# A sequence tower on one core: embedding and first convolution in two halves of 64 sequences, experts' norm in rounded parts

## The edit

1. The table rows are gathered with token pairs on partitions: 25 gathers of 128 rows fill 32 blocks of 100 pairs (16 sequences, both positions of a pair); the rows on partitions 100 to 127 are moved by DMA into seven further blocks. The norm is made there on VectorE (`bn_stats` and Newton steps) and applied by ScalarE, which writes `region`; the turns, products and stores of the embedding are gone. The weights of its norm are folded into the first filter.
2. The first 64 sequences are finished in `phase_embed`; the other 64 are gathered and normalised inside `phase_ffn` of the first layer, which also holds the first convolution, in two halves: the batch (64 sequences) is stationary, the Toeplitz rows (200 columns) move, and the result is copied and turned back. The Toeplitz blocks are loaded once for each half, in five slots where there were two.
3. The second convolution keeps its form, with three products a channel for four, unrolled, with five slots.
4. The experts' two norm products take a high and a low rounded (fp32r) part each. GpSimd makes both parts of the stream and the low part of the square.

```diff
+EIGHT = 2 * SEQ_TILE
+GATHERS = 2 * EIGHT
+HALF_PAIRS = NB // EIGHT // 2
+ROW_SLOTS = 2
+SUPER = 2 * EIGHT
+SUPERS = NB // SUPER
+MAIN = 25
+BLOCKS = 2 * SUPER
+MOVED = BLOCKS - MAIN
+TOEP_SLOTS = 5
+CONV_STEPS = HID // CH
+SECOND_HALF = SEQ_TILES // 2 - 1
+FIRST_GATHERS = SUPERS // 2 * MAIN
+AHEAD = 10
+NORMAL_AFTER = (1, 3, 6, 9, 12)
+APPLY_AFTER = (0, 2, 5, 8, 11)
...
+class Rows:
+    def gather(self, pool, G, first, last):
+        for i in range(first, last):
+            group, q = i // MAIN, i % MAIN
+            slot = group % ROW_SLOTS
+            if q == 0:
+                at_least(pool, self.applied, BLOCKS * (group - ROW_SLOTS + 1))
+            pool.indirect_dma_start(self.rows[:, slot, q * HID:(q + 1) * HID], None, G.dram["item_emb"],
+                                    bass.IndirectOffsetOnAxis(ap=self.ids[:, i:i + 1], axis=0)
+                                    ).then_inc((self.early_here if q < GATHERS else self.late_here)[slot], 16)
+    def move(self, sp, group):
...
+        for q in range(MOVED):
+            src = self.rows[NJ + 4 * q:NJ + 4 * q + 4, slot, 0:MAIN * HID].rearrange("r (g h) -> r g h", h=HID)
+            sp.dma_start(self.rows[0:NJ, slot, (MAIN + q) * HID:(MAIN + q + 1) * HID], src).then_inc(self.moved[slot], 16)
+    def normalise(self, dve, pair):
...
+        dve.tensor_tensor(tokens, tokens, self.pos[:].unsqueeze(1).to_broadcast([NJ, EIGHT, PC]),
+                          ALU.add).then_inc(self.summed, 1)
+        for g in range(GATHERS):
+            dve.bn_stats(st[:, g, :], self.rows[0:NJ, slot, cols + g * HID:cols + (g + 1) * HID]).then_inc(self.counted, 1)
...
+        for turn in range(3):
+            follow(dve.scalar_tensor_tensor(out=self.trial[:], in0=guess, scalar=-0.5, in1=guess, op0=ALU.mult,
+                                            op1=ALU.mult))
+            follow(dve.tensor_tensor(self.trial[:], self.trial[:], self.total[:], ALU.mult))
+            follow(dve.scalar_tensor_tensor(out=guess, in0=self.trial[:], scalar=1.5, in1=guess, op0=ALU.add,
+                                            op1=ALU.mult))
...
+    def apply(self, act, G, pair):
...
+        for g in range(GATHERS):
+            b, par = pair * EIGHT + g // 2, g % 2
+            act.activation(G.bp[0:NJ, par * HID:(par + 1) * HID, b], self.rows[0:NJ, slot, cols + g * HID:cols + (g + 1) * HID],
+                           ACT.Identity, bias=self.shift[:, k, g:g + 1],
+                           scale=self.guess[:, k, g:g + 1]).then_inc(self.applied, 1)
...
 def phase_embed(nc, G):
...
+                for pair in range(HALF_PAIRS):
+                    R.normalise(dve, pair)
+                    for part in work.get(pair, ()):
+                        part()
...
+class Conv:
+    def products(self, pe, G, t, part):
+        n, b = self.sequences, part * self.sequences
...
+        for pair in range(2):
+            for par in range(2):
+                rows = NJ + 1 - par
+                for side in range(2):
+                    ch = 2 * pair + side
+                    mm = pe.matmul(self.banks[t % 2][quad(side), pair * SEQ:(pair + 1) * SEQ],
+                                   G.bp[0:rows, par * HID + CH * t + ch, b:b + n], G.toep[0:rows, slot, ch, par:par + SEQ],
+                                   start=(par == 0), stop=(par == 1), skip_group_check=True)
+    def turn(self, pe, G, t, part):
...
+        for par in range(2):
+            for pair in range(2):
+                first = (2 * par + pair) * 128
+                mm = pe.transpose(self.banks[2 + t % 2][0:NJ, first:first + 128],
+                                  self.turning[:, t % 2, pair * SEQ + 1 - par:(pair + 1) * SEQ:2], G.ident[:])
...
+        copy(self.turning[:, t % 2, :], self.banks[t % 2][:, 0:2 * SEQ]).then_inc(self.held[t % 2], 1)
...
 def phase_conv(nc, G, layer):
-                                    mm = pe.matmul(
-                                        po[k][bank][0:NJ, (2 * po_par + ch) * NB:(2 * po_par + ch + 1) * NB],
-                                        toep[0:rows, k, 2 * bank + ch, a:a + SEQ - 1:2],
...
+                            pe.matmul(out[:, :, ch, :], kernels(1, NJ + 1), G.bp[:, row:row + HID + 1:HID, :], start=True,
+                                      stop=False, skip_group_check=True)
+                            for par in range(2):
+                                mm = pe.matmul(out[:, par, ch, :], kernels(2 - 2 * par, NJ),
+                                               G.bp[0:NJ, (1 - par) * HID + row, :], start=False, stop=True,
+                                               skip_group_check=True)
...
 def phase_ffn(nc, G, layer):
...
             @block.tensor
...
+                if front:
+                    C.on_tensor(pe, G, 0)
+                    for s in range(SECOND_HALF):
+                        step(s, s % 2)
+                    pe.wait_ge(R.applied, 2 * HALF_PAIRS * GATHERS)
+                    pe.wait_ge(gelu_done, 4 * SECOND_HALF)
+                    C.on_tensor(pe, G, 1)
+                    for s in range(SECOND_HALF, NT + 3):
+                        step(s, s % 2)
...
             @block.scalar
...
+                if front:
...
+                    for t in range(CONV_STEPS + 1):
+                        if t < CONV_STEPS:
+                            C.hold(act, copy, t, 0)
+                        if t >= 1:
+                            C.rows(act, copy, G, t - 1, 0)
...
             @block.vector
...
+                if front:
+                    for early_pair in range(HALF_PAIRS, HALF_PAIRS + 2):
+                        R.normalise(dve, early_pair)
+                    pair = HALF_PAIRS + 2
+                    for t in range(SECOND_HALF + 1):
+                        step(t, t % 2)
+                        if t in NORMAL_AFTER:
+                            R.normalise(dve, pair)
+                            pair += 1
+                    for last_pair in range(pair, 2 * HALF_PAIRS):
+                        R.normalise(dve, last_pair)
+                    for t in range(0, CONV_STEPS, 2):
+                        C.hold(dve, dve.tensor_copy, t, 1)
+                        C.rows(dve, dve.tensor_copy, G, t, 1)
+                    for t in range(SECOND_HALF + 1, NT + 6):
+                        step(t, t % 2)
...
 def phase_experts(nc, G, out):
+            @block.gpsimd
+            def _(pool):
+                def step(t, k):
+                    n, q = t, t - 1
+                    if exists(n, NT):
...
+                        at_least(pool, centered_ready, n)
...
+                        pool.tensor_copy(pair(stream_parts[:, 0, :]), tile).then_inc(stream_high, 1)
...
+                        pool.tensor_tensor(pair(stream_parts[:, 1, :]), tile, pair(stream_parts[:, 0, :]),
+                                           ALU.subtract).then_inc(stream_low, 1)
+                    if exists(q, NT):
...
+                        pool.tensor_tensor(square_parts[:, 1, :], square[:, :], square_parts[:, 0, :],
+                                           ALU.subtract).then_inc(square_low, 1)
...
-                        pe.matmul(norm[:, :], G.center_m[:], stream[:, ds(n * S4, S4), :], start=True,
+                        pe.wait_ge(stream_low, n + 1)
+                        pe.matmul(norm[:, :], G.center_r[:], stream_parts[:, 0, :], start=True, stop=False)
+                        pe.matmul(norm[:, :], G.center_r[:], stream_parts[:, 1, :], start=False,
                                   stop=True).then_inc(centered_ready, 1)
...
-                        pe.matmul(norm[:, :], G.mean_m[:], square[:, :], start=True, stop=True).then_inc(variance_ready, 1)
+                        pe.wait_ge(square_high, n + 1)
+                        pe.wait_ge(square_low, n + 1)
+                        pe.matmul(norm[:, :], G.mean_r[:], square_parts[:, 0, :], start=True, stop=False)
+                        pe.matmul(norm[:, :], G.mean_r[:], square_parts[:, 1, :], start=False,
+                                  stop=True).then_inc(variance_ready, 1)
...
                         act.activation(square[:, :], norm[:, :], ACT.Square).then_inc(square_ready, 1)
+                        act.activation(square_parts[:, 0, :], norm[:, :], ACT.Square).then_inc(square_high, 1)
```

More of the change, by code:

```diff
@@ L435, in phase_embed @@
 def phase_embed(nc, G):
[L439 to L442, removed]
+    D, R = G.dram, G.rows
     with ExitStack() as ctx:
@@ L484, in _ @@
             def _(sp):
[L485 to L488, removed]
+                sp.dma_start(R.ids[:], D["ids"]).then_inc(R.ids_here, 16)
+                sp.dma_start(R.pos[:], D["pos"]).then_inc(R.pos_here, 16)
                 for dst, src in weights:
@@ L494, in _ @@
                     sp.dma_start(dst[:], src).then_inc(G.attention_loads, 16)
[L496 to L517, removed]
+                R.move(sp, 0)
@@ new lines, in _ @@
+                sp.wait_ge(prep_copied, 4)
+                for l in range(LAYERS):
```

(150 more changed lines are left out.)

208 lines of the change are left out of this document (120 added, 88 removed).

## The program it belongs to

```python
x = item_emb[input_ids] + pos_emb[None, :, :]          # 128 x 200 tokens, 64 channels
x = _ln(x, ln0_w, ln0_b)
for l in range(2):
    f = jnp.fft.rfft(x, axis=1, norm='ortho')
    w = (cw[l, :, :, 0] + 1j * cw[l, :, :, 1])[None]
    y = jnp.fft.irfft(f * w, n=200, axis=1, norm='ortho')   # a circular convolution per channel
    x = _ln(y + x, fln_w[l], fln_b[l])
    h = jax.nn.gelu(jnp.einsum('bsh,hf->bsf', x, d1_w[l]) + d1_b[l], approximate=False)
    h = jnp.einsum('bsf,fh->bsh', h, d2_w[l]) + d2_b[l]
    x = _ln(h + x, iln_w[l], iln_b[l])
...
def _L1_ffn_ref(x, router_w, router_b, W1, b1, W2, b2):     # on a normalised x
    idx = jnp.argmax(xf @ router_w.T + router_b, axis=-1)   # one of 32 experts, 64-16-64
    h = relu(einsum('nd,ndh->nh', xf, W1[idx]) + b1[idx])
    return relu(einsum('nh,nhd->nd', h, W2[idx]) + b2[idx])
```

## Baseline

| | |
|---|---|
| median of 3 runs | 1635.89 us (1635.48 to 1636.77) |
| the profiled execution | 1638.2 us, its span 1636.3 us |
| TensorE matmul busy | 1401.0 us (86%) |
| TensorE weight load busy | 746.1 us (46%) |
| VectorE busy | 912.7 us (56%) |
| ScalarE busy | 847.6 us (52%) |
| GpSimd busy | 352.5 us (22%) |
| mean granted TensorE clock | 0.898 of full speed |

### One profiled run, no edit

One profiled execution on the slowest core, in us unless ns is written; L12 is line 12 of the kernel. 1 busy time (PEld: TensorE's weight loads), 2 busy tenths in 40 slices (PEclk: granted clock), 3 DMA queues, 4 the chain that ended last, 5 costly groups with the idle time before them and its releaser, 6 DMA issues. The chain is left out here.

```text
span 1636.3 us, 28433 instructions
## 1 busy us (share of the span) xinstructions
PE 1401.0 (86%) x9260; PEld 746.1 (46%) x9260; DVE 912.7 (56%) x2818; ACT 847.6 (52%) x1413; POOL 352.5 (22%) x354
## 2 busy tenths in 40 slices
PE   2745555989997989996999987999799989999998
PEld 1311113954446934442566664444366634343443
DVE  4231111169994198885778872444366646666665
ACT  1233221147772167775888865777544424444444
POOL 7777771000000000001100005444255300000000
PEclk9755555999998999997899997999899979999999
DMA  5799984210001200002000001111100000000000
GB/s 79 46 75 53 57 53 26 87 40 2 1 1 33 79 1 1 2 1 81 2 2 2 2 2 33 47 48 49 31 0 0 0 1 27 20 20 26 20 26 26
DMA packets 61341, 45.16 MB, mean 28 GB/s; under 512 B 10042, under 2 KB 54211, under 8 KB 61112
## 3 DMA queue, kind: packets, MB, share of 16 engines
q1 hardware_dynamic: 54840, 37.25, 13.0%
q0 software_dynamic: 6400, 6.57, 6.0%
HBM read 21.96 MB, written 6.81 MB: 18 GB/s over the span
## 5 line engine op out<-in xcount | busy, mean ns | idle before, releaser
L526 POOL DMA_INDIRECT e_rows<-in_item_emb_dram,e_ids x200 | 189.0, 945 | 63.3 <-issue 60.6
L846 ACT ACTIVATE f_g<-f_pf,gelu_b 128x400 f32<-128x400 f32 x256 | 131.4, 595 | 20.2 <-PE f_pf L790 20.2
L708 PE MATMUL c_po<-region,toep 100*100 (+3 forms) x1024 | 122.5, 282 | 16.6 <-PEq L95 6.7
L1650 ACT ACTIVATE x_hm<-x_pf,x_b 128x512 f32<-128x512 f32 x100 | 68.7, 687 | 120.2 <-PE x_pf L1576 119.5
L708 PEld LDWEIGHTS c_po<-region,toep 100*100 100x100 f32 (+1 forms) x1024 | 119.3, 178 | 19.8 <-issue 19.8
L1704 DVE TENSOR_SCALAR x_hm<-x_pf,x_b 128x512 f32<-128x512 f32 x100 | 75.1, 751 | 75.2 <-PE x_pf L1576 70.2
L1003 POOL TENSOR_TENSOR a_wbase<-a_wbase,ident 128x128 f32<-128x128 f32 x2 | 1.2, 638 | 518.6 <-DMA a_wbase<-in_r_base_dram 518.6
L891 DVE BATCH_NORM_STATS2 f_stats<-conv_out 100x6 f32<-100x64 f32 x512 | 108.6, 220 | 0.0
L790 PE MATMUL f_pf<-f_z,d1c 64*64 64x400 f32 x1024 | 103.5, 520 | 2.8 <-ACT f_z L854 2.8
L653 DVE TENSOR_TENSOR e_y<-e_centered,e_rstd 128x512 f32<-128x512 f32 x25 | 17.3, 692 | 150.9 <-ACT e_rstd L167 150.9
L1576 PE MATMUL x_pf<-x_xn,x_w1c 64*128 64x512 f32 x400 | 101.2, 625 | 0.0
(11 more groups left out here) (255 smaller groups left out, 3082.7 us busy)
## 6 DMA issues: line engine op xcount, KB each, us to landing
toep<-lag_kernels SPq DMA_DIRECT2D x32, 314.1 KB
region<-e_x SPq DMA_DIRECT2D x100, 64.0 KB
out_dram<-x_outs SPq DMA_DIRECT2D x25, 256.0 KB, 2.0
r_wa<-expert_w SPq DMA_DIRECT2D x64, 64.5 KB, 1.9
r_wb<-expert_w SPq DMA_DIRECT2D x64, 64.5 KB, 1.8
e_rows<-in_item_emb_dram,e_ids POOLq DMA_INDIRECT x200
expert_w<-in_r_w_dram SPq DMA_DIRECT2D x1, 2193.0 KB, 7.8
e_dft<-in_dft_dram SPq DMA_DIRECT2D x1, 315.6 KB
```

Of the source, the lines that this page charges most:

```text
L526: pool.indirect_dma_start(rows[:, t % SLOTS, q * HID:(q + 1) * HID], None, D["item_emb"], bass.IndirectOffsetOnAxis(ap=ids[:, token:token ...
L708: mm = pe.matmul(po[k][bank][0:NJ, (2 * po_par + ch) * NB:(2 * po_par + ch + 1) * NB], toep[0:rows, k, 2 * bank + ch, a:a + SEQ - 1:2], G. ...
L846: act.activation(g[:, n % 2, 2 * ck + par, :], pf[2 * ck + par][:, 0:COLS], ACT.Gelu, bias=G.gelu_b[:, layer, ck:ck + 1]).then_inc(gelu_do ...
L1650: act.activation(hm[:, 0, ck, :], pf[0][ck % 2][:, :], ACT.Relu, bias=b1[:, ck:ck + 1]).then_inc(relu0, 1)
```

## On the chip

Change in run time: -5.0%.

| | before | after |
|---|---|---|
| median | 1636.33 us (4 runs) | 1553.87 us (1553.29 to 1554.51, 4 runs) |
| ratio | | 0.9496 (95% interval 0.9482 to 0.9511) |
| span of the profiled execution | 1636.3 us | 1552.2 us |
| mean granted TensorE clock | 0.898 | 0.942 |

The account below looks back on a forecast made before the run. It took GpSimd's gathers to bound the kernel up to about 268 us, then TensorE the first feed-forward stage and experts. Front 44, second convolution 6 and experts 18 sum to 68 us: 1568 us, range 1532 to 1604.

Parts of the forecast that it names:

- The main mechanism: Front: with half the gathers needed, the first stage ends near 148 us, 120 us earlier.
- The price in the first convolution: Half-convolutions: 2.6 us a step, 42 us a half, 84 where one convolution took about 68: 16 us back.
- what the insertions cost the first feed-forward stage: First feed-forward stage: 48 us back for normalising on VectorE, 12 us for draining, refilling and a lower clock.
- VectorE's normalising: Some 8 us per eight sequences; five pairs inside the first feed-forward half and one behind it: 48 us back.
- draining, refilling and clock: First feed-forward stage: draining, refilling and a lower clock after the pauses cost 12 us.
- Second convolution: Three weight loads for four, no loop and deeper prefetch save 6 us.
- Experts: Rounded parts for float32 norm products: 24 us over 25 tiles, less 6 us, so 18 us.
- a low part that comes late: Experts: GpSimd's low square part ends some 5 us after the centring, about when TensorE wants it; 6 us off.
- The feared wait: Experts: TensorE waits for GpSimd's low square part; in the slower case it comes late by 2 us each tile.
- The term that was too large: Experts: a float32 norm product takes 1.20 us, 30.0 us in 25 tiles, against 0.71 for the two rounded parts.
- The strongest way to a slower end: Late row slots, VectorE stalls, unhidden weight loads and late square parts cost some 115 us: 1683 us; slower had chance 0.04.

## Review

### Why the prediction was right, and which terms were mis-sized

The forecast was 1568 us in a range of 1532 to 1604 us; 1553.87 us was measured. The main mechanism was right, and every term of the sum had the right sign; the sum (68 us) fell some 14 us short of 82.5, most of it in one step, what the second half's rows cost the first feed-forward stage.

- **Main cause: the first convolution starts after half of the gathers, and the other half hides behind TensorE.** The forecast was a start 120 us earlier. The traces have 126.3 us (279.0 to 152.7 us). With all rows put back into the first stage, and nothing else undone, the kernel took 1633.05 us: this overlap alone is worth 79.2 us. It is not that the embedding got lighter: the whole change without the overlap is only 4.2 us faster than the kernel before, as the new front without it costs some 14 us more (its second convolution starts at 522.4 us, against 508.1), about what the experts gain. The stage was bound by GpSimd, one gather every 1.25 us, in either form.
- **The price in the first convolution** was forecast at 16 us and is 10.9 (64.8 us before, 38.3 and 37.4 after). A step takes 2.4 us, not 2.6. The forecast read this from the 64-column products of the feed-forward stage, and their pipelining carried over. Making the batch stationary is what keeps the halves affordable: with the filter stationary and 64 sequences moving, the kernel took 1648.7 us, and splitting would have lost.
- **The step that was mis-sized and half wrong: what the insertions cost the first feed-forward stage.** The forecast said 48 us for VectorE's normalising, 8 us for each of six groups, plus 12 us of draining, refilling and clock: 60. The stage grew by 50.4 us. With all rows put back into the first stage, but the stage still broken in two for the second half-convolution, it grew by 9.8 us; so the break cost 9.8 and not 12, and the rows 40.7 and not 48. A group's normalising takes 6.5 us, not 8 (1.2 for the addition, 2.1 for 16 statistics that overlap at 0.13 us each, 3.1 for the chain). And VectorE is only one of two causes: ScalarE's 16 scalings, 5.46 us in a block, fall at the same tiles and hold `f_z`, the copy that TensorE's first products read, about as long as VectorE holds `f_scaled`, the scaled tile that TensorE turns. Leaving out VectorE's statistics gave 1.8 us, cutting ScalarE's scaling 5.0 us, both together 22.8 us. The forecast had not counted ScalarE in this stage at all. That its price came out near is in part luck: the two blocks run side by side.
- **The clock** belongs to the same step. Behind a stall of 4.6 us that ended at 263.15 us, the granted clock was 0.50 (1.2 GHz) from 263 to 266 us and 1.00 again from 268 us; the four groups of products up to the next `f_pf` took 5.3 us instead of 3.1. This stall cost half as much again as its own length.
- **Second convolution:** forecast 6 us, measured 4.6 by the traces. No run separated its three edits.
- **Experts:** forecast 24 us, less 6 for a low part that comes late, 18 in all. With the norm back in float32 the kernel took 1568.21 us, so 14.3 us; by the traces the stage is 15.8 us shorter. In the steady state a tile takes 11.31 us instead of 12.10, 20 us over 25 tiles, and about 4 of them are lost at the start. The feared wait came in the first two tiles only (3.6 and 3.9 us): GpSimd's cast took 0.62 us and its subtractions 1.28 and 1.43, less than the 1.1 and 1.8 that the forecast had from the stage before. The term that was too large was the float32 product: the forecast took 1.20 us for one, a mean over all tiles, with the first ones in it that ran at a granted clock of 0.50 (2.07 us each). In the steady state it takes 1.08 to 1.13 us, while the two rounded parts take 0.70 to 0.74, as forecast (0.71). The saving is 0.39 us a norm, not 0.49.

The strongest way to a slower end needed late row slots, VectorE stalling TensorE in both halves, unhidden weight loads and 2 us of wait in every expert tile. GpSimd waited 0.6 us in all for a free slot. VectorE did stall TensorE, but in the first half only, where the rows are. The other two didn't come about.

### What to carry to other kernels

Where a stage is bound by an engine that has nothing else to do, and the next by another, splitting the batch is worth nearly the hidden part of the first: here 123.6 us of earlier start for 44.3 us given back. When side work is put into a full pipeline, price the block on every engine that gets a share of it, at the tile where it lands. Two blocks that land together cost about as the longer, and taking one away shows little (1.8 or 5.0 us, against 22.8 for both), so only the experiment that cuts both tells. And a price that is read as a mean over a whole stage has the slow start of the stage in it.

Spreading the scalings over the tiles, four at a time, wasn't tried and is the first thing to try. By the Trainium skill (Perfetto Trace Analysis, Optimizing Scalar/DVE Operations), where ScalarE or VectorE isn't full but leaves gaps on other engines, "breaking up instructions may allow work to be completed sooner". The block here is 16 instructions already; what would be broken up is the block, and no run here shows what that gives.

### What the runs showed of the hardware

- **GpSimd beside VectorE.** With GpSimd casting and subtracting in the experts, VectorE's three 256-column operations with both inputs in SBUF that fall beside it took 1320, 870 and 680 ns on average instead of 425. In one tile GpSimd works from 1407.9 to 1411.4 us, and the three start at 1408.08, 1408.83 and 1410.84 us; a reduction of the same 256 columns, with one input, starts between them at 1410.30 and takes 420 ns as always. VectorE went from 62.05 to 82.43 us busy in 100, and TensorE stayed busy for all 100 us. With the experts' norm back in float32, and GpSimd idle, all three were back at 425 ns. The Trainium skill (GPSIMD Engine Reference, Specifications) has GpSimd's SBUF interface shared with VectorE, with contention for VectorE's instructions that have two SBUF inputs; this trace agrees.
- **A 64-column product with a 100 x 100 block to load is paced by neither its columns nor the clock.** In the run with the filter stationary, 512 records took 85.6 us in the first half, at a granted clock of 1.00 (2.4 GHz), and 511 took 85.4 us in the second, at 0.50 (1.2 GHz) although TensorE's records have no gap there. That is 0.167 us a record, where the kernel before took 0.119 us (61.1 us for 512) with 128 columns and the same blocks. The clock had fallen ahead of the second half, in a pause of 6.8 us, and didn't rise in the 85 us that followed. Windows of that run, one in each half:

```profile
150.00:200.00 50.00, 48.88 (x294) 48.91 (x294) 6.22 (x35) 5.82 (x11) 36.68 (x39) 1.00 0.33 77
...
350.00:400.00 50.00, 47.21 (x283) 47.21 (x284) 2.77 (x4) 5.13 (x13) 0.00 (x0) 0.50 0.18 53
```

  What lengthens the weight load from 171 to 284 ns there stays open. The Trainium skill (TensorE: Matmul & The Clock Gate, LDWEIGHTS) puts a load at its columns over 1.2 in ns, 83 ns for 100 columns. The shortest float32 load of 100 columns in these runs takes 123 ns, so the measurement decides.
- **Small scalings are paid by the instruction.** 16 scalings of 64 columns took 5.46 us, 0.34 us from one to the next; one over the same 1024 columns took 2.13 us. By the Trainium skill (ScalarE: Activation LUTs, What ACT_TABLE_LOAD costs) an instruction with two pointer operands and 64 columns is estimated at 186 + 2 x 93 + 53 = 425 ns, less 93 of overlap: 332 ns. The trace agrees within 3% on the distance from one to the next; a single one lasts 480 ns, longer than 425. For 1024 columns the same gives 1225 ns; here, with a write that strides over sequences, it was 2130.
